# Causal mask of the geometric weights moved from two constant TensorE products to a GpSimd select, with a new order on all engines

**Profile.** The page is one execution under the profiler, slowest core; times in us unless marked ns, Lnnn a source line. Parts: engine busy times, 40 slices in busy tenths (PEclk is TensorE's granted clock), DMA queues, the critical chain, the costliest instruction groups (busy, mean ns, idle before and its releaser), DMA issues. The chain is left out here.

```text
span 372.7 us, 7086 instructions
## 1 busy us (share of the span) xinstructions
PE 313.4 (84%) x2086; PEld 209.0 (56%) x2086; DVE 265.3 (71%) x770; ACT 237.3 (64%) x522; POOL 171.0 (46%) x205
## 2 busy tenths in 40 slices
PE   3599787999997999999997625777989999998873
PEld 1344343565544554565544413545878989977772
DVE  2365337678776877779788881288899999999442
ACT  1148774887769677887789431545467767765443
POOL 2133213343443344332432431047998789798500
PEclk9999999999998999999999956678899999999999
DMA  7990000000000000000000100000000000000000
GB/s 224 264 330 3 1 0 2 4 14 16 15 16 1 16 15 14 3 16 15 15 17 14 30 1 0 0 3 0 2 1 29 17 17 30 14 17 28 30 28 31
DMA packets 13638, 12.01 MB, mean 32 GB/s; under 512 B 2000, under 2 KB 13008, under 8 KB 13600
## 3 DMA queue, kind: packets, MB, share of 16 engines
q1 hardware_dynamic: 13600, 11.56, 10.1%
HBM read 9.46 MB, written 2.10 MB: 31 GB/s over the span
## 5 line engine op out<-in xcount | busy, mean ns | idle before, releaser
L319 POOL TENSOR_TENSOR a_g_diag<-a_g_max,diag_mask 80x512 f32<-80x512 f32 x16 | 20.3, 1269 | 91.0 <-DVE a_g_max L777 91.0
L971 POOL TENSOR_TENSOR c_h<-c_h 128x512 f32<-128x512 f32 x32 | 40.0, 1275 | 7.1 <-DVE c_h L1288 7.1
L980 POOL TENSOR_TENSOR c_h<-c_h 128x512 f32<-128x512 f32 x32 | 40.0, 1274 | 0.0
L398 ACT ACTIVATE a_p_ts<-wide,a_less 128x128 f32<-128x128 f32 x128 | 34.8, 397 | 3.9 <-DVE a_less L767 3.9
L1162 PE MATMUL wide<-had,c_h 128*128 128x128 f32 x256 | 31.8, 277 | 2.5 <-DVE c_yo L1334 2.5
L1162 PEld LDWEIGHTS wide<-had,c_h 128*128 128x128 f32 x256 | 29.8, 192 | 4.3 <-issue 4.1
L702 DVE SCALAR_TENSOR_TENSOR a_rot_c<-bank,a_rstd,cos_t 128x320 f32<-128x320 f32 x16 | 8.8, 551 | 32.2 <-PE bank L512 32.2
L615 PE MATMUL bank<-w_o,a_att 128*128 128x256 f32 x128 | 30.5, 381 | 1.4 <-issue 0.8
L1269 DVE SCALAR_TENSOR_TENSOR c_z<-wide,w_step,c_s_row 128x512 f32<-128x512 f32 x32 | 23.9, 746 | 10.6 <-PE wide L1138 8.7
L1138 PE MATMUL wide<-c_q_T,w_tern_all 128*128 128x256 bf16 x192 | 29.5, 291 | 1.0 <-DVE c_z L1269 0.6
L512 PE MATMUL bank<-w_qkv,a_xT 128*128 128x384 f32 x64 | 27.4, 555 | 1.2 <-DVE w_qkv L693 1.2
(11 more groups left out here) (156 smaller groups left out, 845.2 us busy)
## 6 DMA issues: line engine op xcount, KB each, us to landing
x_res<-in_x SPq DMA_DIRECT2D x4, 512.0 KB, 6.9
b_vT<-in_ctxT SPq DMA_DIRECT2D x16, 128.0 KB, 2.2
out<-c_yo SPq DMA_DIRECT2D x16, 128.0 KB, 1.7
w_raw_all<-in_wg SPq DMA_DIRECT2D x1, 1024.0 KB, 7.7
w_raw_all<-in_wu SPq DMA_DIRECT2D x1, 1024.0 KB, 9.7
w_raw_all<-in_wd SPq DMA_DIRECT2D x1, 1024.0 KB, 11.8
w_o_raw<-in_Wo SPq DMA_DIRECT2D x4, 128.0 KB, 5.8
w_in<-in_Wq SPq DMA_DIRECT2D x1, 256.0 KB, 3.7
```

The costliest lines, as they stand in the source:

```text
L319: nc.gpsimd.tensor_tensor(cut(g_diag[p]), spread(g_max[p][:, :], 1, REP), cut(diag_mask), ALU.mult).then_inc(A["gd"], 1)
L398: nc.scalar.activation(p_ts[p][:, h * P:h * P + P], scores[:, h * P:h * P + P], ACT.Exp, scale=SCALE, bias=less[p][:, h:h + 1]).then_inc(A ...
L971: nc.gpsimd.tensor_tensor(h2[:, q, s, :], h1[:, q, :], h1[:, q + 2, :], ALU.subtract if s else ALU.add).then_inc(d_l2[q][s], 1)
L980: nc.gpsimd.tensor_tensor(h3[p][:, s, o, :], h2[:, 0, s, :], h2[:, 1, s, :], ALU.subtract if o else ALU.add).then_inc(d_l3[s], 1)
```

**Timings so far.**

| what | us |
|---|---|
| median of 3 runs | 373.64 (373.08 to 374.23) |
| the profiled execution | 374.56, with a span of 372.7 |
| PE busy in the span | 313.4 (84%) |
| DVE busy | 265.3 (71%) |
| ACT busy | 237.3 (64%) |
| POOL busy | 171.0 (46%) |
| granted TensorE clock, mean | 0.954 of full speed |

**Computes.**

```python
def block(x, ...):
    x = x + attention(layernorm(x))
    x = x + wkv(time_decay, time_first, layernorm(x), ctx)
    x = x + ffn(layernorm(x))

def attention(x):                       # q, k with rotary turn; k, v repeated over heads
    causal = tril(ones(T, T))
    scores = where(causal, q @ k.T * DH ** -0.5, -1e9)
    out = softmax(scores) @ v
    qp, kp = q[..., :3] @ dirs[h], k[..., :3] @ dirs[h]     # one number per token and head
    geo = where(causal, qp[..., :, None] * kp[..., None, :], -1e9)
    geo_out = softmax(geo) @ v
    out = out + head_scales * (geo_out - out)
    return out @ Wo
```

**Modification.** The two constant products of `mask_geo` are gone; `score_geo` starts its own accumulation. `exp_geo` writes to a new single buffer `w_g`, for all pairs of tokens, and a new GpSimd step `causal` copies it to `e_g` with zeros where the key lies behind the query. `sums` and `weighted` wait for that copy. The lists of all five engines are put in another order, some steps are moved to another stage of the pipeline (on TensorE `turn_rotated`, `turn_ends`, `mask_scores` and `score` from `b` to `a`, `turn_keys` from `f` to `g`, `output` from `e` to `f`, `sums` from `d` to `c`), and the waits that guard shared banks are counted anew. The number of stages stays 7.

```diff
@@ -180,6 +180,7 @@
             g_diag = sa("a_g_diag", [ROWS, REP * P])
             e_s = sa("a_e_s", [P, H * P])
             e_g = sa("a_e_g", [P, H * P])
+            w_g = ph.enter_context(nc.sbuf_tensor("a_w_g", [P, H * P], F32))
             v_now = [ph.enter_context(nc.sbuf_tensor(f"a_v_now{n}", [P, KVH * DH], F32)) for n in range(3)]
             vT = sa("b_vT", [P, KC, P])
             bst6 = sa("b_st6", [P, 6])
@@ -217,7 +218,7 @@
             kt = wide[:, 2, 0:C]
             yt = bank[1][:, C:2 * C]
 
-            names = ("nb ps tp t1 xT proj rc rs vs qq qk tq qkT dq red rw krow scan M gd sc mx es geo eg pd pn ln inv "
+            names = ("sel nb ps tp t1 xT proj rc rs vs qq qk tq qkT dq red rw krow scan M gd sc mx es geo eg pd pn ln inv "
                      "att wo x1 bst agg bve rsb bxn kt e en ev evn se sev dnm num lnb invb y yt x2 st6 mv ve rstd").split()
             A = {n: sem(f"sa_{n}") for n in names}
 
@@ -319,21 +320,33 @@
                     nc.gpsimd.tensor_tensor(cut(g_diag[p]), spread(g_max[p][:, :], 1, REP), cut(diag_mask),
                                             ALU.mult).then_inc(A["gd"], 1)
 
+                def causal(u, p):
+                    need(pool, A["eg"], u + 1)
+                    need(pool, A["pn"], u - 1)
+                    need(pool, A["pd"], u - 1)
+                    nc.gpsimd.affine_select(e_g[p][:, :].rearrange("s (h t) -> s h t", h=H), w_g[:, :].rearrange("s (h t) -> s h t", h=H),
+                                            pattern=[[0, H], [1, P]], compare_op=ALU.is_ge, fill=0.0, base=0,
+                                            channel_multiplier=-1).then_inc(A["sel"], 1)
+
                 def deviation2(u, p):
                     need(pool, A["bve"], u + 1)
                     need(pool, A["bxn"], u - 1)
                     nc.gpsimd.tensor_tensor(brstd[p][:, :], bve[p][:, :], neg_half[:, 0:1], ALU.pow).then_inc(A["rsb"], 1)
 
                 def body(a, b, c, d, e, f, g):
+                    if b is not None:
+                        diagonal(*b)
+                    if c is not None:
+                        causal(*c)
+                    if g is not None:
+                        history(*g)
+                    if a is not None:
+                        queries(*a)
+                        keys(*a)
+                    if g is not None:
+                        present(*g)
                     if f is not None:
                         deviation2(*f)
-                    if a is not None:
-                        queries(*a)
-                        keys(*a)
-                        diagonal(*a)
-                    if f is not None:
-                        history(*f)
-                        present(*f)
                 pipeline(pool, NB, 7, NB, body)
 
             @block.scalar
@@ -406,9 +419,8 @@
 
                 def exp_geo(u, p):
                     need(act, A["geo"], u + 1)
-                    need(act, A["pn"], u - 1)
-                    need(act, A["pd"], u - 1)
-                    nc.scalar.activation(e_g[p][:, :], geo[:, :], ACT.Exp).then_inc(A["eg"], 1)
+                    need(act, A["sel"], u)
+                    nc.scalar.activation(w_g[:, :], geo[:, :], ACT.Exp).then_inc(A["eg"], 1)
                     if u >= 4:
                         ternary(u - 4)
 
@@ -451,31 +463,31 @@
                     nc.scalar.activation(invb[p][:, :], lnb[p][:, :], ACT.Exp, scale=-1.0).then_inc(A["invb"], 1)
 
                 def body(a, b, c, d, e, f, g):
+                    if b is not None:
+                        turned(*b)
+                    if d is not None:
+                        log_sums(*d)
+                    if b is not None:
+                        key_rows(*b)
+                    if d is not None:
+                        inverse_sums(*d)
                     if a is not None:
                         rows_of_x(*a)
-                    if b is not None:
-                        key_rows(*b)
                     if g is not None:
                         exp_history(*g)
                         exp_present(*g)
+                    if b is not None:
+                        exp_scores(*b)
+                    if a is not None:
+                        values(*a)
                     if c is not None:
-                        exp_scores(*c)
-                    if b is not None:
-                        turned(*b)
-                    if a is not None:
-                        values(*a)
-                    if d is not None:
-                        log_sums(*d)
+                        turned_weights(*c)
                     if g is not None:
                         log_context(*g)
-                    if d is not None:
-                        inverse_sums(*d)
+                    if b is not None:
+                        exp_geo(*b)
                     if g is not None:
                         inverse_context(*g)
-                    if b is not None:
-                        exp_geo(*b)
-                    if c is not None:
-                        turned_weights(*c)
                 pipeline(act, NB, 7, NB, body)
 
             @block.tensor
@@ -500,8 +512,7 @@
                     need(pe, A["xT"], u + 1)
                     need(pe, A["rs"], 2 * u)
                     need(pe, A["vs"], u)
-                    need(pe, A["ln"], u - 3)
-                    need(pe, A["x1"], u - 4)
+                    need(pe, A["ln"], u - 2)
                     need(pe, A["x2"], u - 6)
                     if u == 0:
                         pe.wait_ge(s_wc, KC)
@@ -564,22 +575,16 @@
                                                      p_ts[p][:, h * P:h * P + P], ident[:, :])
                     mm.then_inc(A["tp"], 1)
 
-                def mask_geo(u, p):
+                def score_geo(u, p):
+                    need(pe, A["gd"], u + 1)
+                    need(pe, A["krow"], u + 1)
                     need(pe, A["M"], u + 1)
-                    need(pe, A["krow"], u + 1)
                     need(pe, A["eg"], u)
                     need(pe, A["en"], 2 * (u - 4))
                     for g in range(KVH):
-                        nc.tensor.matmul(geo[:, g * 512:g * 512 + 512], ident_b[:, :], mask_st[:, :],
-                                         start=True, stop=True)
-
-                def score_geo(u, p):
-                    need(pe, A["gd"], u + 1)
-                    need(pe, A["krow"], u + 1)
-                    for g in range(KVH):
                         r = slice(64 * g, 64 * g + 16)
                         mm = nc.tensor.matmul(geo[:, g * 512:g * 512 + 512], k_row[p][r, :], g_diag[p][r, :],
-                                              start=False, stop=True, skip_group_check=True)
+                                              start=True, stop=True)
                     mm.then_inc(A["geo"], 1)
 
                 def weigh(p, out, lhs, s):
@@ -591,15 +596,15 @@
 
                 def sums(u, p):
                     need(pe, A["es"], u + 1)
-                    need(pe, A["eg"], u + 1)
-                    need(pe, A["rs"], 2 * min(u + 4, NB))
-                    need(pe, A["vs"], min(u + 4, NB))
-                    need(pe, A["x2"], u - 3)
+                    need(pe, A["sel"], u + 1)
+                    need(pe, A["rs"], 2 * min(u + 3, NB))
+                    need(pe, A["vs"], min(u + 3, NB))
+                    need(pe, A["x1"], u - 2)
                     weigh(p, pv_den, lambda g: ones[:, 0:DH], A["pd"])
 
                 def weighted(u, p):
                     need(pe, A["es"], u + 1)
-                    need(pe, A["eg"], u + 1)
+                    need(pe, A["sel"], u + 1)
                     need(pe, A["vs"], u + 1)
                     need(pe, A["xT"], min(u + 4, NB))
                     need(pe, A["att"], u)
@@ -607,8 +612,9 @@
 
                 def output(u, p):
                     need(pe, A["att"], u + 1)
-                    need(pe, A["ln"], min(u + 2, NB))
-                    need(pe, A["x2"], u - 2)
+                    need(pe, A["rs"], 2 * min(u + 6, NB))
+                    need(pe, A["vs"], min(u + 6, NB))
+                    need(pe, A["x2"], u - 1)
                     if u == 0:
                         pe.wait_ge(s_wox, REP)
                     for i in range(REP):
@@ -626,7 +632,8 @@
 
                 def turn_y(u, p):
                     need(pe, A["y"], u + 1)
-                    need(pe, A["x1"], min(u + 3, NB))
+                    need(pe, A["ln"], min(u + 5, NB))
+                    need(pe, A["x1"], min(u + 2, NB))
                     need(pe, A["x2"], u)
                     for k in range(KC):
                         mm = nc.tensor.transpose(yt[:, k * P:k * P + P], y[p][:, k * P:k * P + P], ident[:, :])
@@ -635,27 +642,26 @@
                 def body(a, b, c, d, e, f, g):
                     if a is not None:
                         turn_x(*a)
-                    if b is not None:
-                        turn_ends(*b)
```

(78 more changed lines are left out.)

**After the run.** The kernel now needs 1.8% more time.

The kernel became slower: 379.97 us (378.04 to 380.62) against 373.36 us, a ratio of 1.0176 with a 95% interval of 1.0119 to 1.0232. The profiled execution took 380.62 us, with a span of 378.9.

The account below looks back on a forecast made before the run. TensorE was taken to bound the first phase's rounds, with the second phase untouched at 136.70 us. About 11 us off the rounds less 2 us for the drain, some 9 to 10 us, gave 364 us, range 357 to 373.

Parts of the forecast that it names:

- the mask's 0.52 us: First phase: the mask products hold TensorE, which sets the period, 0.52 us a round; 8.3 us over 16 rounds.
- the 0.37 us wait: First-phase rounds: TensorE's 0.37 us wait for ScalarE's copy of the weights should close, the rotated queries' turn following long products.
- Both together: First phase: mask products gone and wait closed leave about 10.6 us a round, 14.2 us less over 16 rounds.
- the 3.2 us taken off the rounds: First-phase rounds: about 11 us counted instead of 14.2, for ScalarE's little slack and GpSimd work that may slow VectorE.
- The select takes about 2.5 us: GpSimd, first phase: select over 128x1024 elements estimated at 2.5 us from an 80x512 product, GpSimd at about 7.2 us a round.
- The drain costs 2 us more: End of the first phase: the select's 2.5 us lie on the path once; 2 us were put down.
- The way to a slower kernel: First-phase rounds: new engine waits form a longer loop, half a microsecond more in each of 16, about 381 us; slower: chance 0.15.

**Why the prediction was wrong.**

The prediction was 364 us, faster; the kernel took 380.0 us, slower. The main cause: the new order lengthens the filling and the draining of the pipeline by more than its shorter rounds give back, and with the select in it TensorE falls to half its clock in parts of the drain. Between the two traces the fill costs 3.7 us (1.8 and 3.1 in two runs with the same code up to the drain), the drain 8.4, and the rounds give 6.5. Of the drain's 8.4 us, 4.5 are the clock: with throw-away products that keep TensorE busy in the last six rounds, and nothing else changed, the drain fell from 56.8 to 52.3 us and the kernel from 380.0 to 374.2 us.

- **TensorE sets the period, so the mask's 0.52 us come off every round.** This step failed. With the mask alone moved to the select, in the old order, a round took 11.48 us instead of 11.49, and the kernel 375.0 us against 373.3. TensorE was busy for 11.12 of 11.49 us, but a loop through VectorE and ScalarE had the same length, and the mask products ran beside its rotation: from the projection to ScalarE's copy of the weights it was 8.80 us without them and 8.79 with them. In the new order the move gained nothing either (10.92 us a round with the select, 10.90 with the mask on TensorE). The sign stood in the profile before: TensorE waited 0.37 us a round for ScalarE's copy of the weights, and a wait that comes back in every round at the same place says that the engine may stand in a loop through others.
- **The new order closes the 0.37 us wait.** Right in kind. With the order alone, and the mask still on TensorE, a round took 10.90 us and TensorE was busy for 10.90 of them. The 0.59 us that the rounds gained (11.49 - 10.90) are the order's: the 0.37 us, and 0.22 by which TensorE's own busy time fell, which the prediction did not have and no run explains.
- **Both together give 10.6 us a round.** They gave 10.92. In the new order TensorE was the limit, but with the mask gone it waits 0.53 us a round for ScalarE's copy of the values, whose chain begins with a small VectorE step that the select stretches (0.84 us; 0.32 with the mask on TensorE). ScalarE's exponentials of the scores start 1.40 us after the projection instead of 0.88, and those 0.52 us are as much as the mask products took. That GpSimd would slow VectorE was in the prediction, but only as a part of the 3.2 us taken off the rounds. Moving the select cut that wait to 0.22 us but stretched another VectorE step from 0.20 to 0.76 us, and the round stayed at 10.85.
- **The select takes about 2.5 us.** It took 1.09; the rate per element of a product with two inputs was the wrong row for it. GpSimd was busy for 6.18 us of a round, not 7.2.
- **The drain costs 2 us more, and nothing was put down for the fill.** This was the costliest miss: the drain cost 8.4 us and the fill up to 3.7. Unit 0 now goes from its turn of x to its scores in one round, before TensorE may turn x of unit 1: that starts at 19.6 us instead of 13.1, and by unit 7 3.7 us are left of it. At the other end the output is done a stage later: the last unit's attention starts at 208.11 us (208.71 before), and its output at 217.57 (211.17 before). With TensorE kept busy at the end the output still started 8.3 us behind that attention (2.5 before); of these 5.8 us more, the drain as a whole lost 3.9 at full clock. The number of stages stayed 7, but that kept neither the fill nor the drain.
- **The way to a slower kernel was a loop longer than the old period, 381 us.** The time is near by luck: the rounds got shorter, and the loss lay at the two ends.

The mask and the order do not simply add. The mask alone costs 1.7 us (375.0 - 373.3), the order alone 2.1 (375.4 - 373.3), both 6.6 (380.0 - 373.4); for the 2.8 us beyond the sum the likely cause is the drain's clock, which is 1.00 between 180 and 200 us with either alone and 0.83 with both, and which cost 4.5 us there.

What stays open: whether another place for the output would win back the 3.9 us of the drain at full clock, how much of the fill is its clock, and where the mask alone lost its 1.7 us. A run with the output back at its old stage in the drain made the last five rounds 5.1 us shorter (35.9 to 30.8) but the first of the six 4.5 us longer, and took 377.6 us, so its price was not isolated by a run. In the fill the clock between 20 and 40 us was 0.76 after and 1.00 before, and 0.83 with the mask alone moved; no run changed it by itself.

**What to carry to other kernels.**

Price a new software pipeline in three parts, filling, full rounds and draining: with 16 units and 7 stages, 0.6 us won per full round were less than what was lost at the two ends. Before counting on work taken off a busy engine, look for a wait that comes back in every round on that engine; if there is one, a loop through other engines may be as long, and nothing is won. Where TensorE drains with long gaps, look at its granted clock there, since a few products that nobody reads can be cheaper than the half rate.

**What the runs showed of the hardware.**

- TensorE's output products took 1.97 to 1.99 us per group at full clock and 3.71 to 3.75 us in the drain of the kernel after, where the clock had fallen to the lower of its two levels (1.2 instead of 2.4 GHz). Before it fell, TensorE had waited 1.15 us for the copy of the weights, worked about 1 us, and waited 2.45 us for y. With six extra products in that gap it waited 1.05 us and the clock stayed at 1.00.
- A VectorE step on 128x8 elements took 0.14 us in the old order and 0.84 us beside the select: it started 0.28 us after the select and ended at 153.07 us, 0.03 us after the select's end at 153.04. A product on 128x48 elements did the same in the run with the select moved: it ended at 160.56, the select at 160.50. Beside a GpSimd product in place of the select, the step on 128x8 elements took 0.32 us with the mask on TensorE (it ended at 153.00, the product at 152.98) and 0.53 us with the select moved (154.75 and 154.71). The Trainium skill, in "SBUF — State Buffer", section "Who interferes with whom", says that GpSimd and VectorE share a pair of ports, which one instruction holds to its end, when VectorE's has two inputs in SBUF or runs in a two-port mode; the ends above agree with that, though no row shows in which mode the step with one input ran.
- A select over 128x1024 elements took 1.09 us on GpSimd, less than its product of 80x512 elements (1.27 us).
